# Four-layer graph network on one core: plain f32 aggregation in the first layer, and a new order of its work on three engines

## What was changed

The aggregation takes the state as one plain f32 tile (`hn`, or `x_in` itself at l = 0) in four f32 matmuls of 128 columns; the high and low parts of it (`high_hn`, `low_hn`) are gone, and a ScalarE copy stands in their place for l > 0. `old_n` reads the same parts of the transposed state as before, but waits for the copy instead of the low part. `old_z` moves to the next turn, ahead of `new_r`. On ScalarE `n` comes one turn earlier, `high_q` in the turn of the aggregation, `high_h` ahead of `r`. The first statistics and normalisations of part 2 come three or four turns earlier, clearing s_own is spread over turns 46 to 49, the lists of the beginning and the end of part 2 have another order (not shown), and the first `bias` of each group waits for both last `y_stored`.

```diff
 ACT_TURN = [
-    (1, "high_q"), (2, "n"), (2, "high_h"), (0, "high_hn"), (0, "copy_x"), (1, "r"), (1, "z"), (1, "not_z"),
+    (0, "copy_x"), (2, "high_h"), (1, "r"), (0, "copy_hn"), (1, "z"), (1, "not_z"), (1, "n"), (0, "high_q"),
 ]
 DVE_TURN = [
-    (0, "edges"), (1, "low_q"), (2, "take"), (2, "h_new"), (2, "low_h"), (0, "low_hn"), (0, "low_x"),
-    (2, "store_y"), (1, "gate_h"), (1, "gate_sum"),
+    (0, "edges"), (2, "take"), (1, "low_q"), (2, "h_new"), (0, "low_x"), (2, "low_h"), (1, "gate_h"),
+    (2, "store_y"), (1, "gate_sum"),
 ]
 PE_TURN = [
-    (0, "transpose_x"), (1, "new_r"), (1, "new_n"), (2, "transpose_result"), (0, "transpose_h"), (1, "new_z"),
-    (0, "old_r"), (0, "aggregate"), (0, "old_n"), (0, "old_z"),
+    (0, "transpose_x"), (1, "old_z"), (1, "new_r"), (1, "new_n"), (0, "transpose_h"), (2, "transpose_result"),
+    (1, "new_z"), (0, "old_r"), (0, "aggregate"), (0, "old_n"),
 ]
...
-                elif name == "high_hn":
-                    if l == 0:
-                        act.wait_ge(x_loaded, at(it, 16, 16))
-                    else:
-                        act.wait_ge(tr_ready[X], at(it, L, l))
-                    nc.scalar.copy(hn_hi[:, X, :], x_in[:, X, :] if l == 0 else HN).then_inc(hn_hi_ready[X], 1)
+                elif name == "copy_hn" and l > 0:
+                    act.wait_ge(tr_ready[X], at(it, L, l))
+                    nc.scalar.copy(hn[:, X, :], HN).then_inc(hn_ready[X], 1)
...
-                elif name == "low_hn":
-                    if l == 0:
-                        dve.wait_ge(x_loaded, at(it, 16, 16))
-                    dve.wait_ge(hn_hi_ready[X], at(it, L, l + 1))
-                    V.tensor_tensor(hn_lo[:, X, :], x_in[:, X, :] if l == 0 else HN, hn_hi[:, X, :].bitcast(F32),
-                                    ALU.subtract).then_inc(hn_lo_ready[X], 1)
...
                     for g in range(G):
-                        mm(IN[:, cols(g)], hn_hi[:, X, cols(g)], edges[:, X, cols(g)], start=True, stop=False)
-                        last = mm(IN[:, cols(g)], hn_lo[:, X, cols(g)], edges[:, X, cols(g)], start=False, stop=True)
+                        last = mm(IN[:, cols(g)], (hn if l else x_in)[:, X, cols(g)], edges[:, X, cols(g)],
+                                  start=True, stop=True)
                     last.then_inc(q_ready[X], 1)
```

More of the change, by code:

```diff
@@ L72 @@
 ACT_EARLY = [
-    (39, "high_h", "normalise", 0, 0), (41, "high_h", "normalise", 0, 1), (43, "high_h", "normalise", 0, 2), (45, "high_h", "normalise", 0, 3),
+    (35, "copy_x", "normalise", 0, 0), (38, "copy_x", "normalise", 0, 1), (41, "copy_x", "normalise", 0, 2), (44, "copy_x", "normalise", 0, 3),
     (48, "end", "copy_x", 0, 0),
@@ L78 @@
     "pads", 1, 1), (12, "low_h", "pads", 0, 2), (13, "low_h", "pads", 1, 2), (14, "low_h", "pads", 0, 3),
-    (15, "low_h", "pads", 1, 3), (36, "low_h", "statistics", 0, 0), (38, "low_h", "statistics", 0, 1), (40,
-    "low_h", "statistics", 0, 2), (42, "low_h", "statistics", 0, 3), (46, "low_h", "pads", 2, 0), (46,
-    "low_h", "pads", 2, 1), (47, "low_h", "pads", 2, 2), (47, "low_h", "pads", 2, 3), (49, "end", "masks",
+    (15, "low_h", "pads", 1, 3), (32, "low_h", "statistics", 0, 0), (35, "low_h", "statistics", 0, 1), (38,
+    "low_h", "statistics", 0, 2), (41, "low_h", "statistics", 0, 3), (46, "low_h", "pads", 2, 0), (47,
+    "low_h", "pads", 2, 1), (48, "low_h", "pads", 2, 2), (49, "low_h", "pads", 2, 3), (49, "end", "masks",
     0, 0)
 ]
-POOL_EARLY = [(37, "end", "deviation", 0, 0), (39, "end", "deviation", 0, 1), (41, "end", "deviation", 0, 2), (43, "end", "deviation", 0, 3)]
+POOL_EARLY = [(33, "end", "deviation", 0, 0), (36, "end", "deviation", 0, 1), (39, "end", "deviation", 0, 2), (42, "end", "deviation", 0, 3)]
 POOL_ORDER = [
@@ L116 @@
 PE_FIRST = [
[L117 to L131, removed]
@@ L132 @@
-    "transpose", 2), (2, "edge_scores", 3), (4, "transpose", 0), (3, "transpose_p", 3), (4, "values", 0), (1,
-    "values", 1), (3, "mix_heads", 0), (3, "mix_heads", 1), (4, "transpose_s", 0), (2, "transpose_p", 4), (1,
+    (1, "values", 0), (3, "transpose", 0), (2, "transpose", 0), (0, "transpose_s", 0), (1, "transpose_s", 0),
+    (3, "values", 0), (2, "values", 0), (0, "scores", 0), (1, "scores", 0), (0, "scores", 1), (0, "transpose_p",
+    0), (1, "scores", 1), (0, "scores", 2), (2, "transpose_s", 0), (3, "transpose_s", 0), (1, "transpose_p", 0),
@@ new lines @@
+    (0, "transpose_p", 1), (1, "scores", 2), (0, "scores", 3), (0, "transpose_p", 2), (2, "scores", 0), (0,
+    "transpose_p", 3), (2, "scores", 1), (1, "scores", 3), (0, "mix_heads", 0), (0, "mix_heads", 1), (1,
+    "transpose_p", 1), (0, "mix_heads", 2), (0, "mix_heads", 3), (1, "transpose_p", 2), (3, "scores", 0), (2,
+    "scores", 2), (1, "transpose_p", 3), (2, "transpose_p", 0), (1, "mix_heads", 0), (1, "mix_heads", 1), (1,
+    "mix_heads", 2), (0, "transpose", 1), (1, "mix_heads", 3), (2, "scores", 3), (3, "scores", 1), (2,
@@ new lines @@
+    "transpose_p", 1), (0, "edge_scores", 0), (0, "edge_scores", 1), (3, "scores", 2), (0, "edge_scores", 2),
+    (0, "edge_scores", 3), (3, "transpose_p", 0), (1, "transpose", 1), (2, "transpose_p", 2), (0, "transpose_p",
+    4), (2, "transpose_p", 3), (0, "mix", 1), (1, "edge_scores", 0), (1, "edge_scores", 1), (1, "edge_scores",
+    2), (2, "mix_heads", 0), (1, "edge_scores", 3), (2, "mix_heads", 1), (2, "mix_heads", 2), (0, "transpose",
+    2), (2, "mix_heads", 3), (0, "values", 1), (1, "transpose_p", 4), (0, "transpose_s", 1), (3, "transpose_p",
@@ L134 @@
+    1), (1, "mix", 1), (0, "scores", 5), (3, "transpose_p", 2), (0, "transpose_p", 5), (2, "transpose", 1), (0,
+    "mix", 2), (3, "scores", 3), (2, "edge_scores", 0), (2, "edge_scores", 1), (1, "transpose", 2), (2,
+    "edge_scores", 2), (2, "edge_scores", 3), (4, "transpose", 0), (3, "transpose_p", 3), (1, "values", 1), (4,
+    "values", 0), (3, "mix_heads", 0), (3, "mix_heads", 1), (4, "transpose_s", 0), (2, "transpose_p", 4), (1,
     "transpose_s", 1), (3, "mix_heads", 2), (3, "mix_heads", 3), (4, "scores", 0), (2, "mix", 1), (4, "scores",
@@ L137 @@
 PE_LAST = [
[L138 removed]
+    (10, "scores", 5), (13, "scores", 2), (13, "transpose_p", 1), (13, "scores", 3), (10, "transpose_p", 5),
     (12, "transpose", 1), (13, "transpose_p", 2), (10, "mix", 2), (12, "edge_scores", 0), (12, "edge_scores",
[L140 to L141 removed]
@@ L142 @@
[L142 to L156, removed]
@@ L157 @@
-    "transpose", 2), (14, "scores", 5), (15, "values", 1), (15, "transpose_s", 1), (14, "transpose_p", 5), (15,
-    "scores", 5), (14, "mix", 2), (15, "transpose_p", 5), (15, "mix", 2),
+    1), (11, "transpose", 2), (12, "edge_scores", 2), (12, "edge_scores", 3), (14, "transpose", 0), (13,
+    "transpose_p", 3), (14, "values", 0), (13, "mix_heads", 0), (11, "values", 1), (14, "transpose_s", 0), (13,
+    "mix_heads", 1), (11, "transpose_s", 1), (13, "mix_heads", 2), (13, "mix_heads", 3), (14, "scores", 0), (11,
@@ new lines @@
+    "scores", 5), (12, "transpose_p", 4), (14, "scores", 1), (11, "transpose_p", 5), (14, "scores", 2), (12,
+    "mix", 1), (11, "mix", 2), (14, "transpose_p", 0), (13, "transpose", 1), (14, "scores", 3), (14,
+    "transpose_p", 1), (13, "edge_scores", 0), (13, "edge_scores", 1), (13, "edge_scores", 2), (14,
+    "transpose_p", 2), (13, "edge_scores", 3), (15, "transpose", 0), (14, "transpose_p", 3), (15, "values", 0),
+    (14, "mix_heads", 0), (15, "transpose_s", 0), (14, "mix_heads", 1), (14, "mix_heads", 2), (15, "scores", 0),
@@ new lines @@
+    (14, "mix_heads", 3), (15, "scores", 1), (15, "transpose_p", 0), (13, "transpose_p", 4), (15, "scores", 2),
+    (15, "transpose_p", 1), (15, "scores", 3), (13, "mix", 1), (15, "transpose_p", 2), (12, "transpose", 2),
+    (14, "transpose", 1), (15, "transpose_p", 3), (12, "values", 1), (15, "mix_heads", 0), (15, "mix_heads", 1),
+    (15, "mix_heads", 2), (15, "mix_heads", 3), (13, "transpose", 2), (12, "transpose_s", 1), (14,
+    "edge_scores", 0), (14, "edge_scores", 1), (13, "values", 1), (14, "edge_scores", 2), (14, "edge_scores",
@@ new lines @@
+    3), (13, "transpose_s", 1), (12, "scores", 5), (15, "transpose", 1), (14, "transpose_p", 4), (15,
+    "edge_scores", 0), (15, "edge_scores", 1), (15, "edge_scores", 2), (15, "edge_scores", 3), (14, "mix", 1),
+    (13, "scores", 5), (15, "transpose_p", 4), (12, "transpose_p", 5), (15, "mix", 1), (13, "transpose_p", 5),
+    (12, "mix", 2), (14, "transpose", 2), (13, "mix", 2), (14, "values", 1), (15, "transpose", 2), (14,
+    "transpose_s", 1), (15, "values", 1), (14, "scores", 5), (15, "transpose_s", 1), (14, "transpose_p", 5),
@@ L159 @@
+    (15, "scores", 5), (14, "mix", 2), (15, "transpose_p", 5), (15, "mix", 2),
 ]
 ACT_FIRST = [
[L161 to L164, removed]
@@ new lines @@
+    "scale", 0), (1, "scale", 0), (3, "copy_values", 0), (2, "copy_s", 0), (0, "scale", 1), (0, "exponential",
```

(54 more changed lines are left out.)

117 lines of the change are left out of this document (50 added, 67 removed).

## The program it belongs to

```python
A = (adj != 0).astype(x.dtype)
h = x
for i in range(3):
    m = jnp.einsum('bnd,de->bne', h, weight[i])
    aggr = jnp.einsum('bst,bsd->btd', A, m)
    gi = aggr @ w_ih.T + b_ih
    gh = h @ w_hh.T + b_hh
    r = sigmoid(i_r + h_r)
    z = sigmoid(i_z + h_z)
    n = tanh(i_n + r * h_n)
    h = (1.0 - z) * n + z * h
x = layernorm(x + h)
```

## Where the time went without the edit

| | value |
|---|---|
| median of 3 runs | 686.72 us |
| the profiled execution: time, span | 684.62 us, 682.9 us |
| TensorE busy | 651.2 us, 95% |
| VectorE busy | 515.2 us, 75% |
| ScalarE busy | 498.6 us, 73% |
| GpSimd busy | 260.8 us, 38% |
| share of the chain that ended last, TensorE | 77% |
| mean granted TensorE clock | 0.982 |
| from 160 to 180 us: TensorE, VectorE, ScalarE busy | 19.96, 17.99, 14.67 of 20 us |
| granted clock in each 20 us from 40 to 300 us | 1.00 |
| granted clock from 300 to 320 us | 0.92 |
| idle of TensorE's weight load behind hn_lo, 40 to 290 us | 6.3 + 5.8 us, 27 times |
| idle of TensorE's weight load behind h_t, same stretch | 6.3 + 5.7 us, 27 times |
| one ScalarE instruction: h_hi, n_g, r_g, nz_g, hn_hi | 0.62, 0.73, 0.69, 0.70, 0.59 us |
| one VectorE instruction: h_t, nzn, h_lo, q_lo, hn_lo, rn | 0.71, 0.70, 0.69, 0.69, 0.69, 0.74 us |
| transposes of h_t in late turns start at | 290.43, 296.42, 302.87 us |
| VectorE's clearing of s_own (L876), twice in those turns | 1.03, 1.02 us |

### One profiled run, no edit

How to read it: one execution, slowest core, us unless ns; L and a number is a source line. 1 busy time by engine, 2 the same in 40 slices (tenths; PEclk the granted TensorE clock), 3 DMA queues, 4 the chain that set the end, 5 groups by cost and what they waited for, 6 DMA issues and landing times.

```text
span 682.9 us, 11766 instructions
## 1 busy us (share of the span) xinstructions
PE 651.2 (95%) x4279; PEld 560.2 (82%) x4313; DVE 515.2 (75%) x1078; ACT 498.6 (73%) x1036; POOL 260.8 (38%) x391
## 2 busy tenths in 40 slices
PE   5999999999999999997999999999999999999983
PEld 3778777878777777776899999999999999999873
DVE  5489898989798888888736677777777777776475
ACT  3667677767676788775665788877888778885765
POOL 0111222212222233323064565645656456644533
PEclk9899999999999999999999999999999999999997
DMA  5303011020303030201100001110111100000002
GB/s 135 94 0 93 1 54 39 23 72 2 92 1 92 1 94 1 62 1 30 33 2 1 6 27 32 33 32 1 32 33 32 32 1 16 16 17 17 1 1 61
DMA packets 45577, 22.45 MB, mean 33 GB/s; under 512 B 3152, under 2 KB 45520, under 8 KB 45520
## 3 DMA queue, kind: packets, MB, share of 16 engines
q1 hardware_dynamic: 44304, 21.70, 11.7%
q10 hardware_dynamic: 1216, 0.00, 0.1%
HBM read 17.51 MB, written 4.19 MB: 32 GB/s over the span
## 4 chain that ended last, share of the span: by engine, by line
PE 77%; DVE 10%; ACT 7%; issue 2%; POOL 2%; DMA 0%; SPq 0%; DVEq 0%; ACTq 0%; POOLq 0%
PE bank_b L1137 4%; PE bank_a L1137 4%; PE bank_b L1110 4%; PE bank_a L983 4%; PE bank_a L1110 4%; PE bank_b L983 4%; PE bank_a L986 3%; PE bank_b L986 3%; PE bank_b L984 3%; PE bank_a L984 3%; PE bank_a L1097 3%; PE bank_a L1101 3%; PE bank_b L1097 2%; PE bank_b L1069 2%; PE bank_a L990 2%; PE bank_a L1025 2%
## 5 line engine op out<-in xcount | busy, mean ns | idle before, releaser
L606 POOL TENSOR_TENSOR zh<-z_g,h_t 128x512 f32<-128x512 f32 x32 | 41.3, 1290 | 145.7 <-ACT z_g L693 145.7
L924 DVE TENSOR_REDUCE top<-score 128x4 fp32r<-128x512 f32 x96 | 64.9, 679 | 36.5 <-ACT score L748 20.9
L623 POOL TENSOR_TENSOR rstd<-ve,minus_half 128x4 f32<-128x4 f32 x64 | 67.6, 1057 | 0.0
L606 POOL TENSOR_TENSOR zh<-z_g,x_t 128x512 f32<-128x512 f32 x16 | 20.7, 1293 | 94.9 <-ACT z_g L693 94.9
L629 POOL TENSOR_TENSOR prob_t<-x_t,edge_a_c 128x512 f32<-128x512 f32 x48 | 48.7, 1042 | 16.4 <-ACT x_t L719 16.1
L681 ACT CAST h_hi<-h_t 128x512 fp32r<-128x512 f32 x32 | 19.8, 619 | 45.5 <-DVE h_t L856 45.5
L639 POOL TENSOR_TENSOR x<-x_t,x 128x512 f32<-128x512 f32 x16 | 20.5, 1280 | 83.7 <-DVE x_t L933 83.7
L618 POOL TENSOR_SCALAR ve<-stats 128x4 f32<-128x4 f32 x64 | 13.5, 210 | 66.2 <-DVE stats L886 63.3
L856 DVE TENSOR_TENSOR h_t<-nzn,zh 128x512 f32<-128x512 f32 x48 | 34.2, 712 | 1.6
L690 ACT ACTIVATE n_g<-npre,b_ih_c 128x512 f32<-128x512 f32 x48 | 34.9, 727 | 0.0
L852 DVE TENSOR_TENSOR nzn<-nz_g,n_g 128x512 f32<-128x512 f32 x48 | 33.8, 703 | 1.5 <-ACT n_g L690 1.0
(11 more groups left out here) (231 smaller groups left out, 2213.6 us busy)
## 6 DMA issues: line engine op xcount, KB each, us to landing
x_in<-in_x SPq DMA_DIRECT2D x8, 512.0 KB, 4.2
typ_in<-in_adj SPq DMA_DIRECT2D x8, 512.0 KB, 5.6
y_all<-in_x SPq DMA_DIRECT2D x8, 512.0 KB, 6.6
typ_in<-in_adj SPq DMA_DIRECT2D x16, 256.0 KB, 3.0
out_x<-score SPq DMA_DIRECT2D x16, 256.0 KB, 2.2
w_raw<-in_L_gnn_w_ih SPq DMA_DIRECT2D x1, 192.0 KB, 2.8
w_raw<-in_L_gnn_weight SPq DMA_DIRECT2D x1, 192.0 KB, 3.0
w_raw<-in_L_gnn_w_hh SPq DMA_DIRECT2D x1, 192.0 KB, 3.1
```

Source lines behind the costliest of these rows:

```text
L606: nc.gpsimd.tensor_tensor(zh[:, X, :], z_g[:, X, :], old[:, X, :], ALU.mult).then_inc(zh_ready[X], 1)
L623: nc.gpsimd.tensor_tensor(rstd[:, Z, n, :], ve[:, Z, n, :], minus_half[:, :], ALU.pow).then_inc(inverse, 1)
L924: V.tensor_reduce(top[:, Z, n, :], g4(score[:, Z, n % H, :]), AX.X, ALU.max).then_inc(top_ready[Z], 1)
```

## On the chip

Faster: a run takes 1.3% less time than it did.

The kernel after took 676.9 us (median of 4 runs, 675.14 to 680.57), the kernel before 686.71 us beside it (4 runs, 685.24 to 686.74). The ratio is 0.9869 with a 95% interval of 0.9826 to 0.9913. The profiled execution took 676.39 us. Each ratio in this document is formed from the fast runs of both sides and so differs a little from the quotient of the two medians; one run, the profiled one of 693.89 us of the kernel with `low_q` ahead of `take`, was a slow one.

The account below looks back on a forecast made before the run. TensorE sets part 1's pace (19.96 of 20 us busy), turns with l > 0 going from 5.99 to 5.7 us. Saving 9.3 us there and about 1.5 us in late turns and statistics: 686.7 - 10.8, about 676 us, 80% range 670 to 682.5.

Parts of the forecast that it names:

- TensorE's own work stays nearly the same: Aggregation in part 1: hardly cheaper, four f32 matmuls 0.89 us against 0.95 us for eight fp32r ones.
- Two waits of TensorE a turn go, for hn_lo and for the new state h_t: Turns with l > 0: stalls ahead of transposes and aggregation, 0.36 us a turn; saves 0.29 us in 32 turns, 9.3 us.
- The bound of 5.63 us: Turn with l > 0: length bound after the two stalls of 0.36 us go, from 5.99 us.
- the new orders tie ScalarE and VectorE in a loop: Turn with l > 0: ScalarE 3.55 us to the end of n, then VectorE 2.1 us, 5.7 us in all.
- The strongest way to the other side: Late r and q_lo: TensorE waits 0.4 us more on new_r, 48 turns, about 692 us; chance of slower 0.06.
- Who earns the gain: Turns with l > 0: hn_lo's removal and the new orders enter one saving, 0.29 us in 32 turns, 9.3 us.
- The late turns ... should give back 0.3 to 0.5 us each: Late turns that clear s_own (6.45 us): 0.3 to 0.5 us less each, with the statistics about 1.5 us in all.
- The seam between the parts was taken for free: Passage from part 1 to part 2: the sum, 686.7 - 10.8, has no term for it.
- reordering part 2 worth nothing: New order of part 2: worth nothing that the rows show.

## Afterwards

### Why the prediction was right in the sum, and where it was wrong

The main cause of the measured outcome is that the aggregation no longer waits for hn_lo, the remainder that VectorE formed behind ScalarE's high part (the aggregation took the state in these two parts, one fp32r product each). A turn begins one of the three steps l = 0, 1, 2 of one half of a pair, and six turns make a pair. With the plain f32 aggregation alone, and every list in its old order, the kernel took 675.27 us against 682.48 (ratio 0.9879, 0.9828 to 0.993), as much as the whole change (0.9869, 0.9826 to 0.9913). With the new orders and the old aggregation it took 722.17 us against 682.87. From the first to the last new state h_t the plain aggregation alone takes 275.7 us where the kernel before takes 285.3; with an idle subtraction on VectorE in the place of the old one it takes 278.1. So 7.1 of the 9.6 us go with the wait and 2.5 with VectorE's time.

- **TensorE's own work stays nearly the same.** Right, though both figures were too high. The prediction put four f32 matmuls at 0.89 us against 0.95 us for the eight fp32r ones, because each f32 matmul of 128 columns stands in the trace as two records. The aggregation after takes 0.81 us from its start to the next instruction. The 0.95 us held 0.1 us of the wait: where the eight fp32r matmuls did not wait, in turns with l = 0 before, they took 0.84 us.
- **Two waits of TensorE a turn go, for hn_lo and for the new state h_t, and a turn with l > 0 falls from 5.99 to 5.7 us, 9.3 us in all.** Right in size. The turn is 5.70 us; six turns take 34.67 us (h_t from 122.00 to 156.67) against 35.85 us (126.30 to 162.15), which is 9.4 us in eight pairs. By the starts of the aggregations three of the six distances fell by 0.30 us and one by 0.19 us, and the two that end at an aggregation with l = 0 by 0.07 and 0.02 us, so turns with l = 0 took almost no part in it, as forecast. The bound of 5.63 us, the old turn less the 0.36 us that shows ahead of the transposes and the aggregation, was too high: matmuls behind a wait were slower as well (0.95 against 0.84 us, 0.41 against 0.35 us), so that the two waits cost about 0.5 us a turn. A new wait of 0.2 us for q_lo, the remainder of the aggregation's result, fills the difference.
- **"the new orders tie ScalarE and VectorE in a loop: h_hi, r, copy, z, not_z, n ... then nzn, q_lo, h_t".** The number was met, the route is not the one that the trace shows. In the trace ScalarE's part, from h_hi to the end of n, is 3.66 us (forecast 3.55) and the rest to the next h_hi 2.02 us (forecast 2.1). But after the change z_g starts when TensorE's product new_z for the same gate ends (176.05 and 0.39 us), not when ScalarE comes free: it starts 0.67 us after ScalarE's copy of the state, where with `low_q` ahead of `take` the two are 0.46 us apart. ScalarE has 0.2 us to spare there, and the only frequent wait of TensorE is that for q_lo:

```profile
174.12 0.50 PE L978 MATMUL bank_a<-q_lo,cw_hi 128*128 128x512 f32 x1
...
176.05 0.39 PE L978 MATMUL bank_a<-q_lo,cw_hi 128*128 128x512 f32 x1
...
176.48 0.69 ACT L691 ACTIVATE z_g<-bank_a,b_gate 128x512 f32<-128x512 f32 x1
...
177.64 0.72 ACT L688 ACTIVATE n_g<-npre,b_ih_c 128x512 f32<-128x512 f32 x1
...
178.46 0.69 DVE L844 TENSOR_TENSOR nzn<-nz_g,n_g 128x512 f32<-128x512 f32 x1 [1.02 <-ACT n_g L688]
...
179.07 0.68 DVE L831 TENSOR_TENSOR q_lo<-bank_b,q_hi 128x512 fp32r<-128x512 f32 x1
...
179.81 0.50 PE L978 MATMUL bank_b<-q_lo,cw_hi 128*128 128x512 f32 x1
```
  This is a timeline of TensorE, ScalarE and VectorE in the kernel after. From the product that waited for q_lo to z_g it is 2.36 us, then 1.16 us to n_g, 0.82 us to nzn, 0.61 us to q_lo and 0.74 us to the same product of the next turn: 5.69 us. This loop is read from the trace, not shown by a run: putting low_q ahead of take was to open it, and made another, longer one (6.04 us a turn, 688.51 us against 682.48).
- **The strongest way to the other side: r and q_lo late, TensorE waits 0.4 us more on new_r (the product of q with the reset gate's weights), about 692 us.** The direction was right for q_lo and the size half of it: 0.2 us a turn, which the two old waits, 0.5 us together, outweigh. The 692 us come out only if 0.29 us are saved in all 48 turns, where the forecast itself saved them in 32.
- **Who earns the gain.** The prediction let the removal of hn_lo and the new orders go together. With the plain aggregation alone the turn was 5.75 us: it brings 0.24 of the 0.29 us. The new orders shorten part 1 by another 3.8 us (the last h_t starts at 300.29 and not 304.11 us), but the whole isn't shorter by anything that can be measured.
- **"The late turns ... should give back 0.3 to 0.5 us each, with the statistics about 1.5 us in all."** Right for the two turns that clear s_own (6.44 and 6.45 us before, 5.68 and 5.71 us after, so 0.47 and 0.45 us beyond the 0.29 us), too small for the sum. The last h_t starts 14.3 us earlier, and the regular turns are 9.4 us of that; the other 4.7 us, with 0.2 us from the start, come from the turns in which VectorE has work of part 2 and from the last one. Four of them were 6.24, 6.71, 6.47 and 6.48 us long before (by the starts of h_t), and the first two lie early in part 1. That it is VectorE's time shows with an idle subtraction of the same size put in the place of the old one, in the kernel with the plain aggregation alone: the regular turns stayed at 5.76 us, and these four went from 5.76, 6.16, 5.91 and 5.91 us back up to 6.28, 6.76, 6.51 and 6.52.
- **The seam between the parts was taken for free.** This is the step that failed: the sum had no term for the wait that GpSimd's first bias addition of each group of part 2 got, though the diff showed it. hn is one tile where hn_hi and hn_lo were two, so the tiles declared behind it lie elsewhere under the tiles of part 2, and the three additions on GpSimd now wait for the last stores. They used to run beside nzn and h_t, which took 1.35 and 1.64 us instead of 0.69 each. Now they run beside VectorE's conversions of_type and mask, which take 3.24 and 1.49 us instead of 1.09 and 0.42, and TensorE waits for s_own, the operand of the first scores, which comes behind them on VectorE. From the last h_t to TensorE's first product with s_own it is 8.4 us with the plain aggregation alone, and 6.1 us with the same kernel, a spare tile in the old place and no such wait: the wait costs 2.3 us there. About 0.6 us of that is only moved, as nzn ahead of the last h_t is short again with the wait, so 1.6 us are left. In the kernel after it is 10.1 us against 6.4 before: VectorE's new list puts five more conversions, 1.7 us, ahead of that s_own, which the prediction, with reordering part 2 worth nothing, did not have either.
- **What the wait costs the whole.** With the wait taken out, the plain aggregation alone took 671.25 us against 682.69 (ratio 0.9832, 0.9782 to 0.9881), with it 675.27 against 682.48 (0.9879, 0.9828 to 0.993); the intervals overlap. From the last h_t to the first mixing of heads it was 17.2 and not 21.7 us, but 2.2 of these 4.5 us lie behind the first product with s_own, where the same work took 11.1 us at a granted clock of 1.00 and 13.3 us at 0.79. So 2.3 us at the seam, 1.6 us net, are shown for the wait, and whether the low clock there belongs to it is open.

By the first mixing of heads, 14.3 us were earned where 10.8 were forecast, and 6.2 (23.7 us from the last h_t, 17.5 before) were given back where nothing was: 8.2 us in the profiled execution, 9.8 us by the medians, about 9 us by the ratio. That this is near the forecast is luck in part, because errors of opposite sign met. Of the 6.2 us, 3.7 are ahead of the first product with s_own. The other 2.5 are not a plain loss, since the new order does four more products with s_own ahead of the first mixing, about 2.8 us by estimate. Behind the first mixing the kernel after takes 350.7 us for what is left and the kernel before 350.8. The granted clock shows why less work took as long: TensorE was at its level of 1.2 GHz from 335.8 to 342.8 and from 595.2 to 598.8 us after, 10.6 us in all, and for 7.2 us before, the last 8 us of each left out.

The kernel after doesn't beat the plain aggregation alone, whose part 1 is 3.8 us longer. In the profiled executions 2.0 us of that are given back up to the first mixing, and from there to the end the one takes 350.7 us and the other 347.6 us. The latter goes with the clock: the plain aggregation alone was granted the full clock from the first mixing to its last 8 us, the kernel after the low level for the 10.6 us above. All four runs of the kernel after had a mean granted clock of 0.977 to 0.984, and those of the plain aggregation alone 0.984 to 0.990. Whether the new orders cause the lower clock was not told apart from chance by a run.

### What to carry to other kernels

When TensorE sets the pace, look for the waits that hide in its full busy share: compare distances between starts with an unbroken run. A split into high and low part for a product of few columns costs a chain of two instructions on two other engines; where the plain f32 form takes TensorE as long, as at 128 columns here, the split is worth dropping, and here the orders around it mattered less. When a tile is dropped, follow what moves in memory: an instruction that gets a new wait for an old tile may land beside another engine's work and cost more there than it did. When two kernels are compared by a mark, see that the same work stands ahead of it, and put the granted clock of the stretch beside its length.
